# Expert tiles of a routed FFN: 35 tiles of 128 rows become 28 of 128 and 7 of 64

### What does this kernel compute?

```python
x = x + jnp.tanh(g_xattn[0]) * _L0_xattn_ref(_layernorm(x, axis=-1), ctx_1024, ...)
x = x + jnp.tanh(g_ffn[0]) * _L0_ffn_ref(_layernorm(x, axis=-1), ...)
...
def _ffn(x, w1, b1, w2, b2):            # 256 -> 1024 -> 256
    h = jax.nn.gelu(x @ w1.T + b1)
    return h @ w2.T + b2
routing = jax.nn.softmax(xf @ router_w.T + router_b, axis=-1)
sel_w, sel_idx = jax.lax.top_k(routing, TOP_K)          # TOP_K = 2 of N_EXPERTS = 8
sel_w = sel_w / sel_w.sum(axis=-1, keepdims=True)
comb = jnp.zeros_like(routing).at[jnp.arange(U)[:, None], sel_idx].set(sel_w)
acc = sum over the experts e of comb[:, e][:, None] * _ffn(xf, w1[e], b1[e], w2[e], b2[e])
return (_ffn(xf, shared_w1, ...) + acc)
```

### Which lines change?

Of the 35 tiles, 7 (numbers 16, 19, ..., 34) have 64 rows. Rows of an expert are counted in units of 64; pairs of units fill tiles of 128 rows, odd units fill the short ones. In a short tile, layer 1 has 64 moving columns; layer 2 has 64 stationary columns, and its 256 output columns are computed as two halves of 128, on the two column halves of the array (`tile_position`). The W2 of a short tile is loaded for it from DRAM (1 MB, two buffers over the space of `xn2`). Rows are loaded three tiles ahead in place of two. The index arithmetic of VectorE grows, and its last part (`route_results`) moves behind the shared expert's first four chunks. The tile loop covers 4 rounds of two tiles; the rest is unrolled.

```diff
+FULL = (B * TQ * TOP) // P
+SHORT = P // 2
+SHORT_TILES = tuple(FULL // 2 + 2 + 3 * k for k in range(TILES - FULL))
+MIXED = FULL // 2
+LOOPED = (MIXED - 2) // 2 - 1
...
-            with engine.Fori(1, (TILES - 3) // 2) as half:
+            with engine.Fori(1, LOOPED) as half:
                 for k in range(2):
                     tile_step(half, k)
+            for half in range(LOOPED, (TILES - 3) // 2):
+                for k in range(2):
+                    tile_step(half, k)
...
+            def load_w2(s):
+                i = SHORT_TILES[s]
+                e = nc.sync.value_load(tile_e[0:1, bass.ds(i, 1)], min_val=0, max_val=NE - 1)
+                if s >= 2:
+                    sp.wait_ge(l2_ps, SHORT_TILES[s - 2] + 1)
+                sp.dma_start(W2S[s % 2].rearrange("p (q n) -> p q n", q=4), w2[bass.ds(e * 4, 4)].rearrange("q p n -> p q n")).then_inc(w2s_in[s % 2], 16)
...
             def tile_step(half, k):
                 i, par = half * 2 + 1 + k, (1 + k) % 2
-                sp.wait_ge(xT_ps, i + 1)
-                load_rows(i + 2, par)
+                if not isinstance(i, int) or i + 3 < TILES:
+                    sp.wait_ge(xT_ps, i + 2)
+                    load_rows(i + 3, 1 - par)
                 load_w1(i + 2, par)
                 store_rows(i - 1, 1 - par)
...
+                if isinstance(i, int) and MIXED - 3 <= i < MIXED - 1:
+                    load_w2(i - MIXED + 3)
+                if short(i - 1) and number(i) + 1 < len(SHORT_TILES):
+                    load_w2(number(i) + 1)
...
-                    last = nc.tensor.transpose(XTp[:, c * P:(c + 1) * P], xg[par][:, c * P:(c + 1) * P], ident)
+                    n = SHORT if short(i) else P
+                    last = nc.tensor.transpose(XTp[:, c * n:(c + 1) * n], xg[par][0:n, c * P:(c + 1) * P], ident[0:n, 0:n])
...
-                        last = mm(Hp[par][:, f // 4, (f % 4) * P:(f % 4 + 1) * P],
-                                  W1[par][:, c * FF + f * P:c * FF + (f + 1) * P], xT[par][:, c, :],
+                        last = mm(Hp[par][:, f // 4, (f % 4) * P:(f % 4) * P + n],
+                                  W1[par][:, c * FF + f * P:c * FF + (f + 1) * P], xT[par][:, c, 0:n],
                                   start=(c == 0), stop=(c == EC - 1))
...
+                if short(i):
+                    pe.wait_ge(w2s_in[number(i) % 2], 16 * (number(i) // 2 + 1))
                 pe.wait_ge(hT_sb, 2 * i + 1)
                 for f in range(FC):
                     if f == 4:
                         pe.wait_ge(hT_sb, 2 * i + 2)
-                    last = mm(Yp[par][:, 0:E], hTe[par][:, f, :],
-                              W2[:, bass.ds(e, 1), f * E:(f + 1) * E].rearrange("p a n -> p (a n)"),
-                              start=(f == 0), stop=(f == FC - 1))
+                    if short(i):
+                        for q in range(2):
+                            last = mm(Yp[par][q * SHORT:(q + 1) * SHORT, 0:P], hTe[par][:, f, 0:SHORT],
+                                      W2S[number(i) % 2][:, f * E + q * P:f * E + (q + 1) * P],
+                                      start=(f == 0), stop=(f == FC - 1), tile_position=(0, q * SHORT), skip_group_check=True)
+                    else:
+                        last = mm(Yp[par][:, 0:E], hTe[par][:, f, :],
+                                  W2[:, bass.ds(e, 1), f * E:(f + 1) * E].rearrange("p a n -> p (a n)"),
+                                  start=(f == 0), stop=(f == FC - 1))
...
             route_tiles()
-            route_results()
             for n in range(1, 4):
                 shared_add(n)
+            route_results()
```

More of the change, by code:

```diff
@@ L69 @@
 CONST, CONST_W = columns(("ident", P), ("headmask", HR), ("parmask", 2))
-ROUTE, ROUTE_W = columns(("lower", TQ), ("expert", NE), ("below", NE * NE), ("tile", TILES), ("room", NE))
+ROUTE, ROUTE_W = columns(("lower", TQ), ("expert", NE), ("below", NE * NE), ("pair", TILES), ("second", TILES),
+                          ("odd", TILES), ("short", TILES), ("room", NE), ("unit", NE))
 def build(nc, x, ctxT, wq, wkv, wo, bq, bk, bv, bo, gates, w1, w2, b1, b2, ws, b1s, b2s, rw, rb, consts, route, out):
@@ L76, in build @@
     sc_d = nc.dram_tensor("sc_d", [B * TQ, 2 * TOP], F32).ap()
-    y_d = nc.dram_tensor("y_d", [TILES * P, E], F32).ap()
+    y_d = nc.dram_tensor("y_d", [FULL * P + (TILES - FULL) * SHORT, E], F32).ap()
     with ExitStack() as ctx:
@@ L91, in build @@
         xall = sb("xall", [TQ, B, E])
-        xn2 = sb("xn2", [TQ, B, E])
+        xn2_all = sb("xn2", [P, B * E])
+        xn2 = xn2_all[0:TQ, :].rearrange("p (b e) -> p b e", b=B)
+        W2S = [xn2_all[:, k * W2N:(k + 1) * W2N] for k in range(2)]
         xn2T = sb("xn2T", [P, EC, B * TQ])
@@ L169, in build @@
         xg = [tail.take(P, E) for _ in range(2)]
-        scratch = Region(work[:, 2 * FC * CH + 2 * E:2 * FC * CH + 2 * E + FF + 512])
+        scratch = Region(work[:, 2 * FC * CH + 2 * E:])
         bne = lambda: scratch.take(TQ, B, NE)
-        lg, pr, oh1, oh2, t1, t2 = bne(), bne(), bne(), bne(), bne(), bne()
+        lg, pr, t1, t2, oh1, oh2 = bne(), bne(), bne(), bne(), bne(), bne()
         teq = scratch.whole[0:1, 0:TILES * (NE - 1)].rearrange("t (i e) -> t i e", e=NE - 1)
-        assert TILES * (NE - 1) <= 2 * B * NE
+        tge = scratch.whole[0:1, 0:TILES * NE].rearrange("t (i e) -> t i e", e=NE)
+        assert TILES * NE <= 3 * B * NE
         hits = scratch.take(TQ, B * NE // 2).bitcast(BF16)
@@ L180, in build @@
         lmax, lsum, p1, p2, i1, i2 = bv_(), bv_(), bv_(), bv_(), bv_(), bv_()
-        cnt, end, base = scratch.take(TQ, NE), scratch.take(TQ, NE), scratch.take(TQ, NE)
-        total = scratch.take(TQ, NE)
+        ne = lambda: scratch.take(TQ, NE)
+        base, total, units, pairs, odds, pair_end, odd_end, pair_at, odd_at = ne(), ne(), ne(), ne(), ne(), ne(), ne(), ne(), ne()
+        odd_row, limit, to_pair, to_odd, place, early_odd = ne(), ne(), ne(), ne(), ne(), ne()
+        above = scratch.take(TQ, 2)
         cnt_i = scratch.take(TQ, NE).bitcast(I32)
         prod = scratch.take(TQ, NE, NE)
-        tef, tsf = scratch.take(1, TILES), scratch.take(1, TILES)
+        row = lambda: scratch.take(1, TILES)
+        odd_no, pair_e, pair_s, odd_e, odd_r, is_pair = row(), row(), row(), row(), row(), row()
         slot_f = scratch.take(TQ, B, TOP)
@@ L228, in build @@
         w1_in = [sem("w1_in0"), sem("w1_in1")]
+        w2s_in = [sem("w2s_in0"), sem("w2s_in1")]
         setup_dve, setup_act = sem("setup_dve"), sem("setup_act")
@@ L268, in tiles_loop, with short, number, stores @@
                 tile_step(0, k)
-            with engine.Fori(1, (TILES - 3) // 2) as half:
+            with engine.Fori(1, LOOPED) as half:
                 for k in range(2):
                     tile_step(half, k)
+            for half in range(LOOPED, (TILES - 3) // 2):
+                for k in range(2):
+                    tile_step(half, k)
+        def short(i):
+            return isinstance(i, int) and i in SHORT_TILES
+        def number(i):
+            return sum(t < i for t in SHORT_TILES)
+        def stores(n, par):
+            return n * 16 if not isinstance(n, int) else 16 * n + 16 * sum(short(par + 2 * k) for k in range(n))
         def wait(engine, s, value):
@@ L345, in load_rows @@
             def load_rows(i, par):
-                r = nc.sync.value_load(tile_r[0:1, bass.ds(i, 1)], min_val=0, max_val=ROWS - 1)
-                sp.dma_start(xg[par], slots_d[bass.ds(r * P, P), :]).then_inc(xg_in[par], 16)
+                r = nc.sync.value_load(tile_r[0:1, bass.ds(i, 1)], min_val=0, max_val=2 * ROWS - 2)
+                n = SHORT if short(i) else P
+                sp.dma_start(xg[par][0:n, :], slots_d[bass.ds(r * SHORT, n), :]).then_inc(xg_in[par], 16)
             def store_rows(i, par):
                 sp.wait_ge(y_sb, i + 1)
-                sp.dma_start(y_d[bass.ds(i * P, P), :], ys[par]).then_inc(y_stored[par], 16)
+                if short(i):
+                    at = FULL * P + number(i) * SHORT
+                    for q in range(2):
+                        sp.dma_start(y_d[at:at + SHORT, q * P:(q + 1) * P], ys[par][q * SHORT:(q + 1) * SHORT, 0:P]).then_inc(y_stored[par], 16)
+                else:
+                    at = (i - number(i)) if isinstance(i, int) else i
+                    sp.dma_start(y_d[bass.ds(at * P, P), :], ys[par]).then_inc(y_stored[par], 16)
             def load_w1(i, par):
@@ L367, in _ @@
             load_w1(2, 0)
+            sp.wait_ge(xT_ps, 2)
+            load_rows(3, 1)
             sp.wait_ge(slots_ready, 3)
@@ L799, in copy_rows @@
                 wait(act, l1_ps, 2 * i - 2)
-                nc.scalar.activation(xT[par], XTp[:, 0:EC * P].rearrange("p (c t) -> p c t", c=EC), ACT.Copy).then_inc(xT_sb, 1)
+                n = SHORT if short(i) else P
```

(101 more changed lines are left out.)

### What does the profiler show before the change?

How to read it: one execution, slowest core, us unless ns; L and a number is a source line. 1 busy time by engine, 2 the same in 40 slices (tenths; PEclk the granted TensorE clock), 3 DMA queues, 4 the chain that set the end, 5 groups by cost and what they waited for, 6 DMA issues and landing times.

```text
span 622.2 us, 15477 instructions
## 1 busy us (share of the span) xinstructions
PE 591.9 (95%) x5160; PEld 490.2 (79%) x5161; DVE 281.5 (45%) x584; ACT 330.9 (53%) x1309; POOL 238.7 (38%) x327
## 2 busy tenths in 40 slices
PE   3788999999999999999999999999999999999997
PEld 2556666666666667788888999999999999999886
DVE  1799999999999999836010000000000000000244
ACT  1578888888888888445214334333333433333320
POOL 3366877777777766647710000000000000000574
PEclk9899999999999999799999999999999999999999
DMA  7523244444445540068537654555555555550353
GB/s 213 143 87 129 93 143 144 143 152 145 143 153 154 162 155 10 10 207 307 181 106 212 190 178 169 177 173 186 201 181 177 173 173 176 189 198 33 97 154 116
DMA packets 53637, 95.41 MB, mean 153 GB/s; under 512 B 8837, under 2 KB 40018, under 8 KB 48978
## 3 DMA queue, kind: packets, MB, share of 16 engines
q1 hardware_dynamic: 49888, 87.04, 42.8%
q0 software_dynamic: 2880, 7.34, 3.8%
q10 hardware_dynamic: 818, 0.36, 0.2%
HBM read 67.96 MB, written 26.77 MB: 152 GB/s over the span
## 4 chain that ended last, share of the span: by engine, by line
PE 49%; POOL 5%; issue 2%; DMA 2%; DVE 0%; SPq 0%; POOLq 0%
PE bank L640 20%; PE bank L653 19%; POOL slots_d L1183 5%; PE bank L502 5%; PE bank L511 4%; DMA work<-slots_d 1%; PE bank L616 1%; PE bank L420 0%; DMA slots_d<-xn,slot_i 0%; PE bank L491 0%; SPq L346 0%; PE bank L481 0%; PE bank L440 0%; PE bank L526 0%; DVE work L969 0%
## 5 line engine op out<-in xcount | busy, mean ns | idle before, releaser
L706 ACT ACTIVATE W<-bank,work 125x112 f32<-125x112 f32 x384 | 129.6, 363 | 34.5 <-DVE work L865 34.5
L1192 POOL DMA_INDIRECT W<-y_d,scf x28 | 26.9, 962 | 273.5 <-DMA y_d<-work 265.3
L640 PE MATMUL bank<-work,W 128*128 128x128 f32 x1120 | 130.8, 275 | 0.0
L640 PEld LDWEIGHTS bank<-work,W 128*128 128x128 f32 x1120 | 127.9, 192 | 0.1
L653 PE MATMUL bank<-W,work 128*128 x560 | 126.5, 380 | 0.0
L1057 DVE TENSOR_TENSOR work<-bank,b_s 128x256 f32<-128x256 f32 x35 | 14.9, 425 | 239.6 <-PE bank L653 239.6
L808 ACT ACTIVATE work<-bank,b_s 128x128 f32<-128x128 f32 x280 | 79.8, 368 | 74.0 <-PE bank L640 74.0
L653 PEld LDWEIGHTS bank<-W,work 128*128 128x128 f32 x560 | 104.0, 191 | 12.6
L706 ACT ACTIVATION_READ_ACCUMULATOR W<-bank,work 125x1 f32 x384 | 82.7, 215 | 0.0
L800 ACT ACTIVATE work<-bank 128x256 f32<-128x256 f32 x35 | 13.5, 384 | 95.7 <-PE bank L616 95.7
L1122 POOL TENSOR_TENSOR W<-W,work 125x128 f32<-125x128 f32 x96 | 37.0, 406 | 65.1 <-DVE work L879 65.0
(11 more groups left out here) (113 smaller groups left out, 688.1 us busy)
## 6 DMA issues: line engine op xcount, KB each, us to landing
W<-in_w SPq DMA_DIRECT2D x35, 1024.0 KB, 4.7
slots_d<-W SPq DMA_DIRECT2D x7, 1408.0 KB, 7.2
W<-in_w SPq DMA_DIRECT2D x32, 256.0 KB, 4.3
W<-in_ctxT SPq DMA_DIRECT2D x16, 375.0 KB, 3.3
slots_d<-W SPq DMA_DIRECT2D x3, 1536.0 KB, 8.5
work<-slots_d SPq DMA_DIRECT2D x35, 128.0 KB, 2.0
y_d<-work SPq DMA_DIRECT2D x35, 128.0 KB, 1.7
WS<-in_ws SPq DMA_DIRECT2D x4, 512.0 KB, 5.2
```

The costliest lines, as they stand in the source:

```text
L640: last = mm(Hp[par][:, f // 4, (f % 4) * P:(f % 4 + 1) * P], W1[par][:, c * FF + f * P:c * FF + (f + 1) * P], xT[par][:, c, :], start=(c = ...
L706: last = nc.scalar.activation(prob[n % PRING][:, h, :], S[:, h // 4, (h % 4) * TQ:(h % 4 + 1) * TQ], ACT.Exp, bias=mx[n % 2][:, h:h + 1], ...
```

### How fast was the old version?

| | before |
|---|---|
| time, median of 3 runs | 621.4 us (621.21 to 622.72) |
| the profiled execution: time / span | 624.09 us / 622.2 us |
| TensorE matmul busy | 591.9 us (95%) |
| ScalarE / VectorE / GpSimd busy | 330.9 / 281.5 / 238.7 us |
| TensorE busy between 315 and 535 us of the span | 218.56 of 220.00 us |
| granted TensorE clock, mean | 0.992 |
| DMA, mean | 153 GB/s |

### Did it help?

New time over old: 0.9829, so faster.

| | before | after |
|---|---|---|
| median time | 621.5 us | 611.71 us (611.52 to 612.9, 4 runs) |
| ratio, 95% interval | | 0.9829 (0.9805 to 0.9853) |
| the profiled execution: time / span | 624.09 / 622.2 us | 611.52 / 609.6 us |

What follows compares the result with a forecast made beforehand. TensorE was taken to bound the tile loop; layer 2 (about 1.5 us), layer 1 (0.25) and the turn (0.1) sum to 1.85 us, times 7 = 13 us. Predicted 609 us, 8 times in 10 between 603 and 614.

Steps and rivals of the forecast that it cites:

- TensorE bounds the loop, and what it saves goes straight to the end, since it also works through the tail: Tile loop: TensorE busy 218.56 of 220 us; savings in seven short tiles reach the end, gathers running beside TensorE's tail.
- Layer 2 of a short tile costs 1.7 to 2.1 us, from attention's 28 ns per instruction on four column quarters: Short tile's layer 2: 32 instructions on two column halves at 54 to 64 ns, saving about 1.5 us.
- Layer 1 gains little, as it waits for 128 weight columns per instruction: Short tile's layer 1: moving columns halve but 32 loads of 128 weight columns stay; saves about 0.25 us, not 1.8.
- the step that scaled the router's 91 ns for 112 columns to 104 ns for 128: Layer 1 estimate: router matmuls' 91 ns scaled by stationary columns to 104 ns, against 112 ns per instruction now.
- The turn gives 0.1 us: Turn of a short tile, 0.21 us in a full tile: claimed to save 0.1 us.
- Nothing else around the short tile: Neighbours of a short tile's pieces: the sum counted only layer 2, layer 1 and the turn, no term for neighbours.
- The sum: Whole loop: 1.85 us saved per short tile, times 7, makes 13 us.
- The 7 MB of additional W2 do no harm: Loop's DMA: about 53 GB/s on top of some 180, below 307 seen; W1's 4.7 us leaves several us of slack.
- Earlier row loads are worth under 1 us: Row loads in the tile loop: loading earlier gains under 1 us, as the loop hardly waits for rows.
- The longer index arithmetic is free: Index arithmetic: the longer version lies beside the scatters and the shared expert's matmuls; no cost was counted.
- The longer wait for W1 behind W2's loads, named as the way to the other side: Short tiles: W2's loads delay following layer 1 by some 2 us, halves overlap poorly, time near 624 us; slower 0.06.

### Why was the prediction right, and which terms were off?

The main cause: in a short tile's second layer, two matmuls work at the same time on the two column halves of the array, so its 32 instructions took 1.90 us where a full tile's 16 take 3.45. Seven times 1.55 us are 10.9 us, of which 9.2 are left once the losses around the short tiles are taken off; the whole loop became 10.1 us shorter. When the two halves were put on the same column half, with everything else kept, the layer took 3.63 us and the kernel 625.44 us, slower than the 621.44 us of the kernel before.

Point by point:

- **TensorE bounds the loop, and what it saves goes straight to the end, since it also works through the tail.** Right for the loop: after the change the only wait of TensorE in it is 0.4 us for the first tile's rows, and it became 10.1 us shorter in the traces, 9.2 from the short tiles and 0.8 from a wait for rows that is gone. Not quite right for the tail: there GpSimd's gathers, which had ended just ahead of TensorE's last chunk, now end last, and the stretch behind the loop grew from 45.1 to 45.7 us. The first gather waits for the stores of the results and begins 3.5 us behind the loop's end instead of 2.7; that the short last tile's two stores are the reason was not tested. The median time fell by 9.8 us, and by 9.3 among the executions at a mean clock of 0.997 (620.89 to 611.63 us).
- **Layer 2 of a short tile costs 1.7 to 2.1 us, from attention's 28 ns per instruction on four column quarters.** Right: 59 ns per instruction, 1.90 us. One half alone needs 113 ns per instruction, so the two gain 3.63 / 1.90 = 1.91 times. The Trainium skill (TensorE: Matmul & The Clock Gate, section "Measured speedup vs the span model") gives 2.38 times for three column tiles of 32 columns, which is 0.79 per tile; the runs here show 0.95 per tile for two of 64.
- **Layer 1 gains little, as it waits for 128 weight columns per instruction.** The mechanism was right, the size off: the step that scaled the router's 91 ns for 112 columns to 104 ns for 128 was too low. It is 110 ns (3.52 us over 32), so that the 0.25 us forecast was 0.06, and the layer 2 behind it gave that back. With half of the weight columns left out, the same instructions took 63 ns each, 2.01 us, and the kernel 602.17 us: this bounds the layer, not its moving columns. The Trainium skill (TensorE: Matmul & The Clock Gate, section "LDWEIGHTS (loading the stationary operand)") gives the time of a load in ns as its columns divided by 1.2, as an estimate 107 for 128; the trace's 110 agrees within 3%. For 64 columns the estimate by that rule is 53 ns, and the run showed 63.
- **The turn gives 0.1 us.** Wrong in sign. The 64-row turn took 0.26 us instead of 0.22, and the layer 1 behind it 3.67 instead of 3.58. With the turn put back to 128 rows, that layer 1 was at 3.57 us again, and the loop 0.8 us shorter: this loss belongs to the 64 rows. The turn itself stayed at 0.27 us, so that its 0.04 us, behind a short layer 2, do not.
- **Nothing else around the short tile.** The sum had no term for the neighbours, and gave no reason. What stands ahead of the short layer 2 became 0.08 to 0.09 us longer in all seven places: layer 1 of a full tile in six, layer 2 of one in the last. It was so too when both halves were put on one column half (3.67 us instead of 3.58), so it does not come from two halves working at once. When the weights of a short tile's layer 1 were cut to 64 columns, 0.10 us appeared ahead of that layer as well. In all these places weights of 64 columns follow weights of 128. That the change of the width is the reason fits this, but no run took it away by itself.
- **The sum.** A short tile saves 1.32 us, not 1.85. Some 0.25 us of the difference are layer 1, 0.23 the turn with the layer 1 behind it, 0.08 what stands ahead of the short layer 2; layer 2 itself gave 0.05 more than forecast. Seven times 0.53 = 3.7 us is what the forecast of 13 us was too high. From 621.5 us, the 9.2 of the short tiles and the 0.8 of the vanished wait, less the 0.6 in the tail, lead to 612.1; measured were 611.71. The forecast of 609 with its range of 603 to 614 held because the range had room for a sum that was too high in all but one of its terms.
- **The 7 MB of additional W2 do no harm.** Right: between 405 and 565 us the rate rose from 179 to 215 GB/s, W1 lands in 5.0 us instead of 4.7, and TensorE waits for no weights.
- **Earlier row loads are worth under 1 us.** Right: alone, in the kernel before, they took away one wait of 0.78 us in the trace, and the time moved by a ratio of 0.9996 (0.9979 to 1.0013).
- **The longer index arithmetic is free.** Right as far as the traces show: the load of the first tile's rows starts 3.3 us after GpSimd's last scatter begins in both (313.6 to 316.9 us before, 310.5 to 313.8 after), so that it waits for the scatters, and TensorE's wait for these rows was 0.65 us before and 0.45 after.

The longer wait for W1 behind W2's loads, named as the way to the other side, did not come.

### What carries over to other kernels?

Here, halving the rows of a tile nearly halved only those matmuls whose rows are the stationary operand, and only with both column halves of the array kept busy; where the rows are the moving operand, ask first what one load of the weights costs, since that is the floor (here 110 of 112 ns). A small matmul in the same stretch with few moving columns shows that floor, but scale it with care. And before a piece is made smaller, look at its neighbours: a turn of half the rows was no shorter, and the layer behind it took 0.09 us more. Last, look again at what ends last: with 10 us less on TensorE, the gathers that ran beside it became the end of the kernel.

### What did the runs show of the hardware that was not expected?

- A transpose of 64 rows was slower than one of 128 rows with half of them useless. Behind the column-half matmuls either took 0.26 to 0.28 us, but the layer behind the 64-row one took 0.09 us more. Behind a full tile's layer 2 (the first short tile) the 64-row one took 0.26 us against 0.21 and made that layer 2 0.09 us longer (3.55 us against 3.46).
- Weights of 64 columns behind weights of 128 cost 0.08 to 0.10 us each time, in the two places where this was seen: ahead of the short layer 2, and ahead of the layer 1 whose weights were cut to 64 columns.
- One 64-column stream alone took 113 ns per 128 moving columns, against 3.45 us / 32 = 108 ns for the same columns in a full tile's 256-column instructions.
- The granted clock of the first 60 us and around 240 to 272 us differs between executions (0.97 and 0.89 in some, 1.00 and 0.95 in others) and goes with a start of the loop that is 2 to 4 us later (315.85 to 319.69 us in these traces), more than the two smaller parts of the change are worth. In the trace before, the clock stood at 0.50 of full speed between 256 and 260 us, which is the lower of its two levels (1.2 and 2.4 GHz); TensorE had been busy for 3.66 of the 4 us from 248 to 252 us, at the full clock.
